# A decoder layer's attention loop, reordered as a pipeline over four units with all fp32r products in one run

### What does this kernel compute?

```python
q, k = rope(hs @ Wq.T), rope(hs @ Wk.T)          # 16 heads of 128
v, g = hs @ Wv.T, hs @ Wg.T
s = clip(hs @ Ws1.T @ Ws2.T + bs2, -32, 32)      # 64 slots a head
z = cumlogsumexp(s, axis=2); es = exp(s); enz = exp(-z)
A = where(causal, q @ k.T * DK ** -0.5, 0)
ok = enz * (A @ es)
qv = softmax(ok)
W2 = where(causal, (qv * enz) @ es.T, 0)
o = W2 @ v
o_n = o * rsqrt(mean(o * o) + EPS) * g_norm_weight
x = layernorm(x + (o_n * g * sigmoid(g)) @ Wo.T)
```

### What was edited?

Each engine's step is reordered, and q and k are projected two units ahead instead of one. TensorE's step now has one run of fp32r products (output projection of unit u-2, slots of u+1, q and k of u+2, values and gates of u+1) and one run of fp32 products. Token weights and outputs of unit u move into step u+1. The token weights go to the q and k banks 0 and 1 instead of 4 and 5, the slots to bank 3; rotated q and k and the inverse sums get a second buffer. The prologue projects q and k of unit 1, loads the cosine tables and the x tile of batch row 1 apart and earlier, and splits the slots' inner product from PSUM, without a copy.

```diff
-        ps_q, ps_k, ps_s = ps[:, 0, :], ps[:, 1, :], ps[:, 0, :]
+        ps_q, ps_k, ps_s = ps[:, 0, :], ps[:, 1, :], ps[:, 3, :]
...
+        def weight_banks(u):
+            return (4, 5) if u == LAST else (0, 1)
...
                 def project_q(n):
-                    after(pe, ve_sc, n)
+                    if n > 2:
+                        pe.wait_ge(ve_wt, 2 * (n - 3) + 1)
...
                 def project_vg(n, tt):
-                    after(pe, ac_val, TT * (n - 1) + tt + 1)
-                    after(pe, ac_th, TT * (n - 1) + tt + 1)
-                    after(pe, ve_gate, TT * (n - 1) + tt + 1)
                     if tt == 0:
+                        after(pe, ac_val, TT * (n - 1) + 1)
+                        after(pe, ac_th, TT * (n - 1) + 1)
+                        after(pe, ve_gate, TT * (n - 1) + 1)
                         after(pe, ve_og, n - 1)
                         after(pe, ac_sq, n - 1)
+                    else:
+                        pe.wait_ge(ve_sc, n + 1)
...
                 def step(u):                     # TensorE
-                    if u > 0:
-                        scores(u)
-                    project_q(u + 1)
+                    scores(u)
...
+                        token_weights(u - 1)
                     slot_scores(u)
-                    project_k(u + 1)
...
+                        outputs(u - 1)
                     turn_scores(u)
...
+                    if u > 1:
+                        project_out(u - 2)
                     slots(u + 1)
+                    if u + 2 < UNITS:
+                        project_q(u + 2)
+                        project_k(u + 2)
+                    project_vg(u + 1, 0)
+                    project_vg(u + 1, 1)
                     if u > 0:
                         turn_outputs(u - 1)
-                    project_vg(u + 1, 0)
                     turn_probs(u)
-                    project_vg(u + 1, 1)
...
-                    token_weights(u)
-                    if u > 0:
-                        project_out(u - 1)
...
-                    outputs(u)
...
                 def step(u):                     # ScalarE
-                    if u > 0:
-                        square(u - 1)
+                    if u > 1:
+                        outputs_turned(u - 2)
                     off_diagonal(u)
...
+                        square(u - 1)
+                    exp_scores(u)
+                    exp_slots(u + 1)
+                    if u + 2 < UNITS:
+                        swap_q(u + 2)
...
+                        swap_k(u + 2)
...
                     square_sums(u)
+                    for tt in range(TT):
+                        gate_tanh(u + 1, tt)
+                        values(u + 1, tt)
...
                 def step(u):                     # VectorE
+                    if u > 0:
+                        slot_weights(u - 1)
                     causal_scores(u)
...
+                    gates(u, 1)
+                    if u > 0:
+                        causal_weights(u - 1)
+                    scaled_scores(u)
...
+                    if u > 1:
+                        low_outputs(u - 2)
+                    max_scores(u)
+                    clip(u + 1)
+                    if u > 0:
+                        mean_square(u - 1)
                     if u > 1:
                         accumulate(u - 2)
...
-                    times_cos(u + 1, ps_q, qcos, pe_q, po_qr, ve_qcos)
-                    scaled_scores(u)
+                    if u + 2 < UNITS:
+                        times_cos(u + 2, ps_q, qcos, pe_q, po_qr, ve_qcos)
+                    cumulate(u + 1)
                     if u > 0:
                         gated(u - 1)
-                    max_scores(u)
-                    times_cos(u + 1, ps_k, kcos, pe_k, po_kr, ve_kcos)
-                    clip(u + 1)
-                    if u > 0:
-                        gates(u, 1)
+                    if u + 2 < UNITS:
+                        times_cos(u + 2, ps_k, kcos, pe_k, po_kr, ve_kcos)
+                    inverse_sums(u + 1)
...
                     gates(u + 1, 0)
-                    causal_weights(u)
...
-                    cumulate(u + 1)
-                    inverse_sums(u + 1)
-                    mean_square(u)
```

More of the change, by code:

```diff
@@ L98, in decoder_layer @@
         gn = sb("gn", [P, 1])
-        rot = sb("rot", [P, 8 * 2 * T])
-        swq, swk, qcos, kcos, qsin, ksin, qr, kr = (rot[:, n * 2 * T:(n + 1) * 2 * T] for n in range(8))
+        rot = sb("rot", [P, 10 * 2 * T])
+        swq, swk, qcos, kcos, qsin, ksin, qr0, qr1, kr0, kr1 = (rot[:, n * 2 * T:(n + 1) * 2 * T] for n in range(10))
+        qr, kr = (qr0, qr1), (kr0, kr1)
         val = sb("val", [P, 2, TT, 2 * DK])
@@ L167, in decoder_layer @@
         ld_wq0, ld_wv0 = sem("ld_wq0"), sem("ld_wv0")
-        ld_xr, ld_mask = sem("ld_xr"), sem("ld_mask")
+        ld_x1, ld_xr, ld_mask, ld_cos = (sem("ld_" + n) for n in ("x1", "xr", "mask", "cos"))
         wq_hi, wk_hi, wv_hi, ws_hi, wo_scaled, wo_hi = (
@@ L173, in decoder_layer @@
         gn_ok, x0_hi, x_hi, x_ok = sem("gn_ok"), sem("x0_hi"), sem("x_hi"), sem("x_ok")
-        ws1_hi, ws1_ok, s1_mm, s1_full, s1_ok = (sem(n) for n in ("ws1_hi", "ws1_ok", "s1_mm", "s1_full", "s1_ok"))
-        s1_cp, s1_last = sem("s1_cp"), sem("s1_last")
+        ws1_hi, ws1_ok, s1_mm, s1_hi, s1_ok = (sem(n) for n in ("ws1_hi", "ws1_ok", "s1_mm", "s1_hi", "s1_ok"))
         pe_q, pe_k, pe_s, pe_vg, pe_a, pe_p, pe_okt, pe_qet, pe_w2, pe_o, pe_ogt, pe_wo = (
@@ L286, in project_q @@
                     p, b = divmod(n, B)
-                    after(pe, ve_sc, n)
+                    if n > 2:
+                        pe.wait_ge(ve_wt, 2 * (n - 3) + 1)
+                    elif n > 0:
+                        pe.wait_ge(ve_qcos, n)
+                        pe.wait_ge(ac_swq, n)
                     if b == 0:
@@ L294, in project_k @@
                     p, b = divmod(n, B)
-                    after(pe, ve_kcos, n)
-                    after(pe, ac_swk, n)
+                    if n > 2:
+                        pe.wait_ge(ve_wt, 2 * (n - 3) + 2)
+                    elif n == 2:
+                        pe.wait_ge(s1_ok, 6)
+                    elif n == 1:
+                        pe.wait_ge(ve_kcos, 1)
+                        pe.wait_ge(ac_swk, 1)
                     if b == 0:
@@ L316, in slots @@
                     p, b = divmod(n, B)
-                    pe.wait_ge(ve_qcos, n + 1)
-                    pe.wait_ge(ac_swq, n + 1)
+                    if n < 3:
+                        pe.wait_ge(s1_ok, 2 * n + 2)
+                    after(pe, ac_val, TT * n)
+                    after(pe, ac_th, TT * n)
+                    after(pe, ve_gate, TT * n)
                     if b == 0:
@@ L355, in turn_probs @@
                     pe.wait_ge(ac_exp, u + 1)
+                    if u < LAST:
+                        pe.wait_ge(ve_cum, u + 2)
                     for tt in range(TT):
@@ L362, in token_weights @@
                     pe.wait_ge(ve_qet, u + 1)
-                    for h in range(2):
+                    if u + 2 < UNITS:
+                        pe.wait_ge(ve_qcos, u + 3)
+                        pe.wait_ge(ac_swq, u + 3)
+                        pe.wait_ge(ve_kcos, u + 3)
+                        pe.wait_ge(ac_swk, u + 3)
+                    elif u < LAST:
+                        pe.wait_ge(ve_wt, 2 * u)
+                    for h, bank in enumerate(weight_banks(u)):
                         m = slice(h * M, (h + 1) * M)
                         e = es[m, b % 2, T:2 * T]
-                        pe.matmul(ps_aw[:, h, 0:T], e[:, 0:P], qeT[m, 0:T], start=True, stop=True)
-                        pe.matmul(ps_aw[:, h, T:T + P], e[:, P:T], qeT[m, P:T], start=True, stop=True).then_inc(pe_w2, 1)
+                        pe.matmul(ps[:, bank, 0:T], e[:, 0:P], qeT[m, 0:T], start=True, stop=True)
+                        pe.matmul(ps[:, bank, T:T + P], e[:, P:T], qeT[m, P:T], start=True, stop=True).then_inc(pe_w2, 1)
                 def outputs(u):
@@ L387, in turn_outputs @@
                     after(pe, ve_acc, u)
+                    if u == 0:
+                        pe.wait_ge(s1_ok, 4)
                     for g in range(4):
@@ L414, in _ @@
                 slot_inner(0)
-                pe.wait_ge(ld_con, 16)
[L417 to L426, removed]
+                pe.wait_ge(x_ok, 2)
+                project_q(1)
+                project_k(1)
+                slots(0)
+                project_vg(0, 0)
+                project_vg(0, 1)
+                pe.wait_ge(ld_con, 16)
                 def turn_x1(b):
@@ L513, in step @@
                 def step(u):
-                    if u > 0:
-                        scores(u)
-                    project_q(u + 1)
+                    scores(u)
                     if u == 0:
-                        pe.wait_ge(s1_full, 2)
+                        slot_inner(1)
+                    else:
```

(200 more changed lines are left out.)

79 lines of the change are left out of this document (38 added, 41 removed).

### What did one profiled run look like?

How to read it: one execution, slowest core, us unless ns; L and a number is a source line. 1 busy time by engine, 2 the same in 40 slices (tenths; PEclk the granted TensorE clock), 3 DMA queues, 4 the chain that set the end, 5 groups by cost and what they waited for, 6 DMA issues and landing times.

```text
span 531.4 us, 10737 instructions
## 1 busy us (share of the span) xinstructions
PE 507.1 (95%) x3602; PEld 444.1 (84%) x3602; DVE 426.3 (80%) x876; ACT 308.1 (58%) x845; POOL 268.8 (51%) x216
## 2 busy tenths in 40 slices
PE   4789999999999999999999999999999989899996
PEld 4668888888888888888888888888888857789895
DVE  2778888898888888888888888888888976767675
ACT  3646755575657565756665666566656543536533
POOL 1355664566457554845484548455745534212011
PEclk9899999999999999999999999999999998999999
DMA  7275020002000200020001001100000020000001
GB/s 250 101 279 223 1 84 3 21 1 85 1 21 1 86 0 21 2 86 4 17 14 74 21 2 43 43 22 2 1 1 2 0 80 1 1 1 22 20 1 39
DMA packets 5733, 22.31 MB, mean 42 GB/s; under 512 B 560, under 2 KB 1840, under 8 KB 4144
## 3 DMA queue, kind: packets, MB, share of 16 engines
q1 hardware_dynamic: 5680, 21.64, 11.4%
HBM read 20.59 MB, written 1.05 MB: 41 GB/s over the span
## 4 chain that ended last, share of the span: by engine, by line
PE 89%; DVE 3%; issue 2%; ACT 0%; POOL 0%; POOLq 0%; DVEq 0%; ACTq 0%
PE ps L278 51%; PE ps L333 5%; PE ps L366 4%; PE ps L343 3%; PE ps L380 3%; PE ps L382 3%; PE ps L381 3%; PE ps L473 3%; PE ps L389 3%; PE ps L334 2%; PE ps L450 2%; PE ps L367 1%; PE ps L357 1%; PE ps L351 1%; PE ps L345 1%
## 5 line engine op out<-in xcount | busy, mean ns | idle before, releaser
L1230 POOL TENSOR_TENSOR rot<-rot,con 128x512 f32<-128x512 f32 x64 | 82.0, 1282 | 74.8 <-ACT rot L591 72.2
L591 ACT ACTIVATE rot<-ps 64x512 f32<-64x512 f32 x128 | 76.0, 594 | 48.3 <-DVE rot L850 46.8
L278 PE MATMUL ps<-xh,wh 128*128 128x256 f32 x256 | 78.9, 308 | 6.5 <-DVE wl L938 6.5
L1251 POOL TENSOR_TENSOR rstd<-ss,con 128x4 f32<-128x4 f32 x32 | 32.6, 1019 | 81.7 <-DVE ss L912 81.7
L278 PE MATMUL ps<-xl,wh 128*128 128x256 f32 x256 | 72.9, 285 | 0.0
L278 PE MATMUL ps<-xh,wl 128*128 128x256 f32 x256 | 72.9, 285 | 0.0
L642 ACT ACTIVATE sq<-ps 128x512 f32<-128x512 f32 x32 | 19.1, 598 | 79.8 <-PE ps L382 79.8
L278 PEld LDWEIGHTS ps<-xh,wh 128*128 128x128 f32 x256 | 49.5, 193 | 11.8 <-DVE xl L963 6.5
L881 DVE RECIPROCAL enzT<-cum 128x256 f32<-128x256 f32 x32 | 56.1, 1753 | 1.1
L278 PE MATMUL ps<-wh,xh 128*128 128x512 f32 x128 | 55.5, 434 | 0.9 <-POOL wl L1255 0.9
L617 ACT ACTIVATE ee<-ps,nmx 128x64 f32<-128x64 f32 x128 | 38.5, 312 | 21.5 <-DVE nmx L893 21.2
(11 more groups left out here) (142 smaller groups left out, 1469.8 us busy)
## 6 DMA issues: line engine op xcount, KB each, us to landing
wraw<-w_pairs SPq DMA_DIRECT2D x7, 1088.0 KB, 5.0
woraw<-wo_pairs SPq DMA_DIRECT2D x8, 256.0 KB, 2.7
ctxf<-ctx_feat SPq DMA_DIRECT2D x1, 2048.0 KB, 7.6
ctxt<-ctx_tok SPq DMA_DIRECT2D x1, 2048.0 KB, 12.2
acc<-x_tok SPq DMA_DIRECT2D x1, 1024.0 KB, 9.5
w1raw<-w SPq DMA_DIRECT2D x1, 1024.0 KB, 14.1
rot<-w SPq DMA_DIRECT2D x1, 1024.0 KB, 4.9
ctxf<-x_feat SPq DMA_DIRECT2D x1, 768.0 KB, 9.3
```

Source lines behind the costliest of these rows:

```text
L278: mm = pe.matmul(o, a, b, start=first and n == 0, stop=last and n == len(ops) - 1)
L591: return act.activation(o, i, ACT.Copy)
L1230: po.tensor_tensor(heads(dst[:, :]), heads(src[:, :]), sin2, ALU.mult).then_inc(done, 1)
L1251: po.tensor_tensor(rstd[:, :], ss[:, :], con[:, C_HALF:C_HALF + 4], ALU.pow).then_inc(po_rstd, 1)
```

### How fast was the old version?

| what | value |
| --- | --- |
| median of 3 runs | 531.64 us |
| the profiled execution's own time | 533.17 us |
| its span on the core | 531.4 us |
| TensorE (PE) busy over the span | 507.1 us, 95% |
| VectorE (DVE) busy | 426.3 us, 80% |
| ScalarE (ACT) busy | 308.1 us, 58% |
| GpSimd (POOL) busy | 268.8 us, 51% |
| TensorE busy from 36 to 442 us | 401.65 of 406.00 us, granted clock 1.00 |
| TensorE busy from 0 to 36 us | 23.24 of 36.00 us, granted clock 0.95 |
| one step, from one `scores` to the next | 246.18 to 259.13, 12.95 us |
| the product with the cosine (L850), mean of 64 | 685 ns |

### Did it help?

The edit cost 10.9% of the run time.

The kernel after takes 590.45 us (median of 4 runs, 589.02 to 591.43) against 531.93 us for the kernel before in the same comparison: a ratio of 1.1086, 95% interval 1.1065 to 1.1107. It is 58.5 us slower. The direction was forecast, the size was not: 563 us was predicted, 543 to 582.

The account below looks back on a forecast made before the run. TensorE was taken to set the loop's pace: a step of 12.95 - 1.0 + 1.7 + 0.4 = 14.05 us, 32 us more over some 29 steps, with the ends cancelling at about 2 us each; 563 us, range 543 to 582.

Parts of the forecast that it names:

- The main cause: First value and gate product of unit u+1 waits for VectorE's gating of unit u-1: TensorE idle about 1.7 us a step.
- The step that failed: TensorE's step: one fp32/fp32r pair left of six, at 0.2 us a pair, so 1.0 us less work a step.
- the forecast's rival: VectorE's gating ends under the q and k projections: step about 12.2 us, kernel 509 us; chance of faster 0.10.
- The waits of the first half: Scores to outputs: TensorE waits 0.4 us a step on causal products and the low part of the turned outputs.
- The ends: Prologue saves about 2 us by earlier tables and x tile; the last step gives about 2 us back.
- The clock: TensorE's clock might fall in the new waits, putting the time above the forecast; no size given.

### Why the kernel became slower, and why the prediction fell short

**The main cause, and the forecast had it right.** In the new order the values and gates of the next unit go into the bank in which the attention outputs of the unit before still lie, and must wait until VectorE has gated those. VectorE's order puts the gating behind the clip of the next unit's slots, and these are computed by TensorE only some 3 us earlier, just before the q and k projections. So VectorE works from clip to gating for 4.1 us, and TensorE has 2.9 us of q and k to set against it, with a hand-over at either end. TensorE stood idle there for 1.56 us in each of 28 steps of the trace. Counted from start to start, the stretch from the first q product to the last value product takes 7.42 us in the mean of steps 2 to 29, and 5.63 us where the same matmuls run with no waits: the wait costs 1.79 us a step, 50 us in all. The forecast said 1.7 us.

Moving VectorE's mean square ahead of the clip and its gating right behind it brought the kernel from 590.45 to 554.27 us; giving the outputs a bank of their own, with VectorE's order left alone, brought it to 556.34 us. With the gating early and the splits of the next weights moved out of its way it took 536.36 us, against 532.64 us for the kernel before in that comparison: 54 of the 58.5 us.

That the size of this wait came out so well is in part luck: in one step of the trace VectorE took 4.09 us where 4.4 were forecast, and the two hand-overs together 0.57 us (0.20 before the clip, 0.37 behind the gating) where 0.25 were, and the two errors cancel.

That an operation which is ready has to stand behind one which is not is what the Trainium skill says of VectorE too ("PSUM — Partial Sum Buffer", section "Engine vs sequencer instructions": the queues of ScalarE, VectorE and GpSimd are strictly first in, first out). The trace agrees: in a step in which TensorE waited 1.62 us for the gating, VectorE sat idle 1.33 us before the clip, while the squares for the mean square behind it had been ready since 247.26, before that idle time began.

**The step that failed: what the new order saves.** The forecast took 0.2 us for each pair of changes between fp32 and fp32r products (into fp32 and back) and subtracted 1.0 us a step for five pairs fewer. Bare matmuls in the two orders, with no waits, take 12.99 and 12.78 us: the saving is 0.21 us, 0.04 us a pair. One more pair, put into a loop without the wait, made its regular step 12.93 us instead of 12.89. Half of the term was read from the first fp32r product behind a change, which holds the engine 0.32 us instead of 0.23. The matmul before it had handed over 0.08 us early, so the row showed a shift and not a cost. The other half, the cost of entering fp32, was in part work: the token weights start 0.10 us late behind fp32r products, and just as late behind other fp32 products. The fp32 products of a step take 5.38 us by themselves and the fp32r ones 7.40, which together are the 12.78 us. Over 29 steps 0.79 us too much is 23 us, most of the 27 us by which the forecast fell short. It also means that the change could not gain much: 31 x 0.21 = 6.5 us with no new wait at all. So the forecast's rival, a kernel of 509 us if the gating got ahead, could not have come true either.

**The waits of the first half** (scores, token weights, slot scores and outputs without a projection between them) were forecast at 0.4 us a step, about twice too much. From the scores to the output projection a step takes 4.85 us in the mean of steps 2 to 29, and the bare matmuls 4.64: 0.21 us. Of these, 0.13 us stand in front of the slot scores in every such step, on the causal products as forecast. The rest falls in one step of four in front of the output projection, and goes away when the weight splits are moved. This gave back 5 to 6 of the 23 us.

**The ends.** Up to the second step the kernel gained 1.5 us, where 2 were forecast. The last two steps and what follows lost 7.6 us, where 2 were forecast. In the last but one step there is no q and k left to project, and the moments of the first finished rows stand on VectorE ahead of the gating, so that TensorE waited 5.09 us there. What the remaining 4.6 us behind it consist of was not taken apart; a version with the early gating in which a normalisation and a weight copy gave way to the attention had a last stretch of 102.5 us, about as long as before the change, but its step ahead of that was 1.6 us longer.

**The clock** was named as a risk and played no part in the loop: the granted clock from 60 to 420 us is 1.00 in both traces. It fell in the wait of 5.09 us: from 475.0 to 478.5 us it is 0.50, the lower of its two levels (1.2 GHz), and the value products there start 0.43 us apart instead of 0.23, so that the twelve of them take 4.65 us where the bare matmuls take 2.75 at 1.00. The kernel before has a stretch at 0.50 near its end as well (441 to 444 us).

**What the gating had hidden.** With the gating early, splitting the next pair's weights cost a further 18 us; with it late, moving the splits gained 3.9 us. So the splits account for at most 3.9 of the 58.5 us, but they are why moving the gating alone brought back 36 us and not more.

### What carries over to other kernels?

The cost of a boundary is read from the whole stretch around it, or from the same instructions in both orders with no waits (here 0.04 us where one row suggested 0.2). When an order is changed for an engine that never idles, go through the buffers it reuses: for each, count from the latest input of the releasing chain, in the other engine's program order, to its end, and set against it only the work that stands between. And when a wait is taken away, look again at what it covered before judging the repair.

### What did the runs show of the hardware?

The normalisation of two 128x256 tiles on VectorE, of which one takes 0.41 us in the median, took 2.45 us where it ran beside a split on GpSimd. In VectorE's timeline with gating and splits moved:

```profile
441.23 2.45 DVE L1040 TENSOR_SCALAR acc<-acc,mv,root 128x256 f32<-128x256 f32 x2
```

and in GpSimd's of the same kernel:

```profile
440.86 2.35 POOL L1355 TENSOR_TENSOR wl<-w1raw,wh 128x1024 fp32r<-128x1024 f32 x1
```

The split ends at 443.21, and the normalisation 0.47 us behind it. In the version in which the normalisation comes later, the same two tiles took 0.73 us with nothing beside them on GpSimd:

```profile
446.50 0.73 DVE L1040 TENSOR_SCALAR acc<-acc,mv,root 128x256 f32<-128x256 f32 x2
```

Of the 24 such tiles in the first of these kernels only the two that ran beside a GpSimd split are stretched, to 2.13 and 2.42 us; no other takes over 0.42. The Trainium skill has VectorE, in an instruction that uses both of its ports, and GpSimd hold a shared pair of SBUF ports in turn, each for a whole instruction ("SBUF — State Buffer", section "SBUF: two separate sides"). The rows agree with that; that this normalisation is such an instruction, and that it is the ports that it waited for, is not shown by them.
